# A Mamba layer gated by a mixture of experts: dt and u staged four partitions apart, and the last sequence reordered

### Which function is being tuned?

```python
xn = layernorm(x)
# branch 1: selective state space, 16 states per channel
h = layer_norm(xn, ln_g, ln_b);  proj = h @ in_proj_w.T      # x, z, dt_raw, res, B, C, sg
xc = silu(causal_conv4(x) + conv_b);  dt = softplus(dt_raw);  A = -exp(A_log)
# u below is dt * xc
state[t] = exp(dt[t] * A) * state[t-1] + dt[t] * xc[t] * B[t]   # 128 channels x 16 states
y[t] = sum_states(state[t] * C[t]) + xc[t] * D
s[t] = mean_channels(state[t] * sigmoid(sg[t]))
y = group_norm(y, 8 groups) * silu(z)                         # over the channels and all tokens
s_out = concat(y, s) @ out_proj_w.T + res + xn
# branch 2: 16 experts, two per token, and 2 shared ones
g = top2(softmax(xn @ centroids.T + expert_biases))
f = xn + sum_e g[e] * (xn @ Wr[e].T + br[e]) + shared(xn)
out = x + s_out * silu(f)
```

### What does the change do?

dt and u of one sequence now share a tile of single depth, `duv`, that the next sequence overwrites. The first four pairs are broadcast from it as before. For each later pair one copy puts its 16 rows of dt and u into every fourth partition of a staging tile (partitions 32 to 95, four slots), and one transfer broadcasts the 4 KB rows, dt and u together, to the pair's buffer. The gate rows and the expert biases move to spare partitions of that tile. The queue's order changes: the next sequence's gates are written before the spread of step 6, and that step's spreads come after the gate spreads. In the last sequence the z projection and its sigmoid, and the previous sequence's output product, are done some steps earlier. In the tail the y sums come before the last mean and the residual and z products; the matmuls that fill gaps there go, and 12 are added in the first sequence.

```diff
-        dtv = sb("dtv", [128, 2 * L])
-        uv = sb("uv", [128, 2 * L])
+        duv = sb("duv", [128, 2, L])
+        dtv, uv = duv[:, 0, :], duv[:, 1, :]
+        staged = sb("staged", [128, 2, L])
...
+        g_rows = staged[0:E, 0, :]
+        br = staged[0:E, 1, 0:D]
...
+        du_sp = sb("du_sp", [128, RING, 2, L])
+        dt_sp, u_sp = du_sp[:, :, 0, :], du_sp[:, :, 1, :]
...
-                rows = src[32 * j + w:32 * j + 32:2, slot(n)].unsqueeze(1)
-                eng.dma_start(dst[:, P % RING, :], rows.to_broadcast([PC, PS, L])).then_inc(
...
+            def stage(P):
                 eng.wait_ge(S["dtv_rdy"], P // NP + 1)
                 eng.wait_ge(S["uv_rdy"], P // NP + 1)
+                if P >= 2 * RING:
+                    eng.wait_ge(S[f"du_in{P % RING}"], 16 * (P // RING - 1))
+                eng.dma_start(staged[32 + P % RING:96:4, :, :], channels(P, slice(0, 2))).then_inc(
+                    S[f"staged{P % RING}"], 16)
+
+            def spread_du(P):
+
+                eng.wait_ge(S[f"staged{P % RING}"], 16 * (P // RING))
+                eng.wait_ge(S["da_rdy"], 2 * (P - RING + 1))
+                eng.wait_ge(S["db_first"], P - RING + 1)
+                eng.wait_ge(S["db_second"], P - RING + 1)
+                rows = staged[32 + P % RING:96:4, :, :].rearrange("p k t -> p (k t)").unsqueeze(1).to_broadcast(
+                    [PC, PS, 2 * L])
+                eng.dma_start(du_sp[:, P % RING, :, :].rearrange("p k t -> p (k t)"), rows).then_inc(
+                    S[f"du_in{P % RING}"], 16)
...
-                if 0 < P < PAIRS - RING:
-                    spread_dt(P + RING)
-                    spread_u(P + RING)
...
-                if p == 6 and b < B - 1:
+                if p == 6 and after:
                     gates_to_dram(b + 1)
+                if p < 4 and P:
+                    spread_du(P + RING)
+                if p < 3 and P:
+                    stage(P + RING + 1)
+                if p == 5 and after:
+                    stage(P + 3)
+                    stage(P + 4)
...
+                if p == 5 and after:
+                    spread_du(P + 3)
+                if p > 4 and after:
+                    spread_du(P + 4)
+                    stage(P + 5)
...
             def softplus(n):
...
-                if n > 1:
-                    pool.wait_ge(S["da_rdy"], 2 * NP * (n - 1))
-                    pool.wait_ge(S["uv_rdy"], n - 1)
-                tt("dtv_rdy", dtv[:, slot(n)], spp[:, :], sp[:, :], ALU.add)
+                for P in range(n * NP - RING, n * NP):
+                    pool.wait_ge(S[f"staged{P % RING}"], 16 * (P // RING))
...
+                tt("dtv_rdy", dtv, spp[:, :], sp[:, :], ALU.add)
...
             pair_mean(b, NQ - 1, 0)
+            first_of_last_sums()
+            last_sum()
+            pair_mean(b, NQ - 1, 1).then_inc(S["means_done"], 1)
             pe.wait_ge(S["o1_rdy"], b)
             pe.wait_ge(S["xg_rdy"], PAIRS)
...
-            first_of_last_sums()
+            pe.matmul(work[:, HALVES[0]], w_res, h_last[:, HALVES[0]], start=True, stop=False)
+            gn_mean(b)
+            pe.matmul(xn_ps[:, HALVES[1]], w_res, h_last[:, HALVES[1]], start=True, stop=False)
+            gn_spread(b)
...
-            pair_mean(b, NQ - 1, 1).then_inc(S["means_done"], 1)
-            last_sum()
             pe.wait_ge(S["sv_rdy"], B)
...
-            gn_mean(b)
-            keep_clock(3, da_ps)
-            gn_spread(b)
-            keep_clock(5, da_ps)
```

More of the change, by code:

```diff
@@ L75, in mamba_moe @@
         wsum = sb("wsum", [128, D])
-        br = sb("br", [E, D])
         warm = sb("warm", [128, L // 2], BF16)
@@ L105, in mamba_moe @@
         c_row = sb("c_row", [128, 2, 2, L])
-        g_rows = sb("g_rows", [E, L])
+        g_rows = staged[0:E, 0, :]
+        br = staged[0:E, 1, 0:D]
         bc_rows = sb("bc_rows", [64, L])
@@ L157, in mamba_moe @@
         half_t = o3[:, 0:D]
-        dt_sp = sb("dt_sp", [128, RING, L])
-        u_sp = sb("u_sp", [128, RING, L])
+        du_sp = sb("du_sp", [128, RING, 2, L])
+        dt_sp, u_sp = du_sp[:, :, 0, :], du_sp[:, :, 1, :]
         db = sb("db", [128, DBR, 2, L])
@@ L185, in mamba_moe @@
         pe_z zl_rdy sz_e sz_l sz_rdy zs_rdy pe_sg sg_e sg_l sgs_rdy pe_b0 b_row_rdy pe_b1 pe_c c_row_rdy c_last_rdy bc_rows_rdy bc_out b_in b1_in b1_rdy c_in pe_u0 u0_rdy
-        dt_in0 dt_in1 dt_in2 dt_in3 u_in0 u_in1 u_in2 u_in3
+        staged0 staged1 staged2 staged3 du_in0 du_in1 du_in2 du_in3 dt_in0 dt_in1 dt_in2 dt_in3 u_in1 u_in2 u_in3
         da_rdy db_first db_second scan_done hc_rdy last_hc_dve last_hc_pool means_done sums_done
@@ L204, in hcols, with wait_spread @@
             return slice(n % KEEP * XP + KW - 1, (n % KEEP + 1) * XP)
+        def wait_spread(eng, P, part):
+            if P < RING:
+                eng.wait_ge(S[f"{part}_in{P}"], 16)
+            else:
+                eng.wait_ge(S[f"du_in{P % RING}"], 16 * (P // RING))
         block = ctx.enter_context(nc.Block())
@@ L220, in _ @@
             eng.dma_start(wr[:, :, :], w_r).then_inc(S["wr_in"], 16)
[L221 to L226, removed]
-                rows = src[32 * j + w:32 * j + 32:2, slot(n)].unsqueeze(1)
-                eng.dma_start(dst[:, P % RING, :], rows.to_broadcast([PC, PS, L])).then_inc(
-                    S[f"{name}_in{P % RING}"], 16)
-            def spread_dt(P):
+            eng.dma_start(br, b_r).then_inc(S["br_in"], 16)
@@ new lines, in channels, with spread_first_dt, spread_first_u @@
+            def channels(P, part):
+                w, j = divmod(P % NP, NQ)
+                return duv[32 * j + w:32 * j + 32:2, part]
+            def spread_first_dt(P):
+                eng.wait_ge(S["dtv_rdy"], 1)
+                eng.dma_start(dt_sp[:, P, :], channels(P, 0).unsqueeze(1).to_broadcast([PC, PS, L])).then_inc(
+                    S[f"dt_in{P}"], 16)
+            def spread_first_u(P):
+                eng.wait_ge(S["uv_rdy"], 1)
+                eng.dma_start(u_sp[:, P, :], channels(P, 1).unsqueeze(1).to_broadcast([PC, PS, L])).then_inc(
+                    S[f"u_in{P}"], 16)
@@ L254, in gates_to_dram @@
                 eng.wait_ge(S["g_rows_rdy"], n + 1)
-                eng.dma_start(gates[n], g_rows[:, :]).then_inc(S["gates_out"], 16)
+                eng.dma_start(gates[n], g_rows).then_inc(S["gates_out"], 16)
             def spread_gates(G):
@@ L288, in _ @@
             for P in range(RING):
-                spread_dt(P)
+                spread_first_dt(P)
             for P in range(1, RING):
-                spread_u(P)
+                spread_first_u(P)
+            stage(RING)
             gates_to_dram(0)
-            spread_dt(RING)
-            spread_u(RING)
+            stage(RING + 1)
+            spread_du(RING)
             for G in range(GR):
@@ L298, in _ @@
                 b, p = divmod(P, NP)
-                if p == 4 and b < B - 1:
+                after = b < B - 1
+                if p == 4 and after:
                     rows_to_dram(b + 1)
-                if 0 < P < PAIRS - RING:
-                    spread_dt(P + RING)
-                    spread_u(P + RING)
-                if p == 4 and b < B - 1:
-                    spread_rows(b + 1)
-                if p == 6 and b < B - 1:
-                    gates_to_dram(b + 1)
-                if p == 7 and b < B - 1:
+                if p == 6 and after:
+                    gates_to_dram(b + 1)
+                if p < 4 and P:
[5 more added lines that the diff above has]
+                    stage(P + 4)
+                if p == 7 and after:
                     for G in expert_pairs(b, 6):
                         spread_gates(G + GR)
-                if p != 6 or b == B - 1:
+                if p != 6 or not after:
                     for G in expert_pairs(b, p):
@@ L314, in _ @@
                             spread_gates(G + GR)
+                if p == 4 and after:
+                    spread_rows(b + 1)
+                if p == 5 and after:
[3 more added lines that the diff above has]
+                    stage(P + 5)
                 if P == 3:
@@ L393, in input_product @@
             def input_product(P):
-                dve.wait_ge(S[f"u_in{P % RING}"], 16 * (P // RING + (P % RING > 0)))
+                wait_spread(dve, P, "u")
                 dve.wait_ge(S["b1_rdy"], P // NP) if P >= NP else dve.wait_ge(S["pe_b1"], 1)
@@ L541, in _ @@
             dve.wait_ge(S["sp_ln"], 1)
-            inc(dve.tensor_tensor(dtv[:, 0:L], spp[:, :], sp[:, :], ALU.add), "dtv_rdy")
+            inc(dve.tensor_tensor(dtv, spp[:, :], sp[:, :], ALU.add), "dtv_rdy")
             ln_stats(3)
@@ L549, in _ @@
             dve.wait_ge(S["xc_rdy"], 1)
-            inc(dve.tensor_tensor(uv[:, 0:L], dtv[:, 0:L], xc[:, 0:L], ALU.mult), "uv_rdy")
+            inc(dve.tensor_tensor(uv, dtv, xc[:, 0:L], ALU.mult), "uv_rdy")
             exp_sum(0)
@@ L561, in _ @@
             b = B - 1
-            s_sum(b)
             y_sum(b)
@@ L565, in _ @@
```

(90 more changed lines are left out.)

### Where does the old version spend its time?

The page is one execution under the profiler, slowest core; times in us unless marked ns, Lnnn a source line. Parts: engine busy times, 40 slices in busy tenths (PEclk is TensorE's granted clock), DMA queues, the critical chain, the costliest instruction groups (busy, mean ns, idle before and its releaser), DMA issues.

```text
span 198.2 us, 2601 instructions
## 1 busy us (share of the span) xinstructions
PE 167.3 (84%) x656; PEld 68.5 (35%) x656; DVE 161.1 (81%) x291; ACT 122.8 (62%) x228; POOL 153.2 (77%) x114
## 2 busy tenths in 40 slices
PE   7898778968758999999879998799689656999963
PEld 5552534322222444333335342233122223333341
DVE  2478879779579999999796999999886999976253
ACT  3769895957548777788957496787235223396010
POOL 1021499699977989999789999999799966968900
PEclk9999999999969999999999999999969999999995
DMA  5788999997999899959996999599959999000101
GB/s 144 238 285 193 228 192 263 250 247 188 286 329 230 294 246 246 251 125 262 285 269 177 301 282 307 139 263 269 256 134 293 299 324 349 31 0 2 53 0 53
DMA packets 20334, 42.54 MB, mean 215 GB/s; under 512 B 2352, under 2 KB 5056, under 8 KB 20192
## 3 DMA queue, kind: packets, MB, share of 16 engines
q1 hardware_dynamic: 20320, 42.38, 78.3%
HBM read 24.48 MB, written 1.38 MB: 130 GB/s over the span
## 4 chain that ended last, share of the span: by engine, by line
DVE 15%; PE 15%; DMA 12%; issue 7%; SPq 4%; POOL 2%; ACT 2%; DVEq 0%; POOLq 0%
DMA g_bc<-gates 8%; PE f_ps L1111 6%; DVE xg L428 5%; DMA gates<-g_rows 4%; DVE hs L417 4%; PE s_ps L1120 2%; DVE db L399 2%; PE y_ps L1141 2%; SPq L228 2%; POOL hc L894 1%; SPq L264 1%; PE y_ps L1160 1%; DVE yv L436 1%; DVE gst L447 1%; ACT sf_t L584 1%
## 5 line engine op out<-in xcount | busy, mean ns | idle before, releaser
L1111 PE MATMUL f_ps<-xg,wr 128*128 128x512 f32 x128 | 64.3, 632 | 20.5 <-DVE xg L428 20.5
L894 POOL TENSOR_TENSOR hc<-hs,c_row 128x1024 f32<-128x1024 f32 (+1 forms) x32 | 74.6, 2332 | 4.7 <-DVE hs L417 4.6
L417 DVE TENSOR_TENSOR_SCAN hs<-da_ps,db 128x512 f32<-128x512 f32 x64 | 74.6, 1207 | 3.6 <-ACT da_ps L584 3.2
L584 ACT ACTIVATE da_ps<-dt_sp,a_neg 128x512 f32<-128x512 f32 x64 | 42.4, 681 | 20.3 <-DVE hs L417 20.1
L894 POOL TENSOR_TENSOR db<-u_sp,b_row 128x512 f32<-128x512 f32 x31 | 39.6, 1277 | 10.8 <-DMA u_sp<-uv 10.2
L428 DVE TENSOR_TENSOR xg<-g_bc,xn_ps 128x1024 f32<-128x1024 f32 x32 | 38.2, 1203 | 11.1 <-DMA g_bc<-gates 11.0
L1111 PEld LDWEIGHTS f_ps<-xg,wr 128*128 128x128 f32 x128 | 23.1, 194 | 58.7 <-DVE xg L428 35.8
L399 DVE TENSOR_TENSOR db<-u_sp,b_ps 128x512 f32<-128x512 f32 x31 | 21.0, 678 | 0.0
L1120 PE MATMUL s_ps<-hs,cst 128*32 128x512 f32 x128 | 17.9, 604 | 0.0
L1141 PE MATMUL y_ps<-hc,cst 128*32 128x512 f32 x124 | 15.8, 612 | 0.0
L1080 PE MATMUL s_ps<-hpad,wx 128*128 128x512 f32 x24 | 11.1, 605 | 0.5 <-ACT hpad L584 0.5
(11 more groups left out here) (174 smaller groups left out, 239.9 us busy)
## 6 DMA issues: line engine op xcount, KB each, us to landing
g_bc<-gates SPq DMA_DIRECT2D x32, 512.0 KB, 7.2
dt_sp<-dtv SPq DMA_DIRECT2D x32, 256.0 KB, 8.1
u_sp<-uv SPq DMA_DIRECT2D x31, 256.0 KB, 7.9
c_row<-bc SPq DMA_DIRECT2D x6, 256.0 KB, 4.8
x_tok<-in_x SPq DMA_DIRECT2D x4, 256.0 KB, 7.7
wr<-in_w_r SPq DMA_DIRECT2D x1, 1024.0 KB, 8.7
x_ch<-in_xT SPq DMA_DIRECT2D x4, 256.0 KB, 8.7
b_row<-bc SPq DMA_DIRECT2D x3, 256.0 KB, 3.8
```

What stands on the lines that cost most here:

```text
L417: inc(dve.tensor_tensor_scan(hs[:, P % RING, k, :], da_ps[:, k * L:(k + 1) * L], db[:, P % DBR, k, :], 0.0, ALU.mult, ALU.add), "scan_done")
L584: act.activation(dst, src, func, **kw).then_inc(S[name], 1)
L894: pool.tensor_tensor(dst, a, b, op).then_inc(S[name], 1)
L1111: mm = pe.matmul(f_ps[:, :], wr[:, e, :], xg[:, G % XG, k, :], start=False, stop=(e == E - 1))
```

### What were the times without the change?

| | |
|---|---|
| time, median of 2 runs | 200.99 us (199.42 to 202.55) |
| profiled execution: its own time, its span | 199.99 us, 198.2 us |
| TensorE, VectorE busy | 167.3 us (84%), 161.1 us (81%) |
| GpSimd, ScalarE busy | 153.2 us (77%), 122.8 us (62%) |
| DMA queue q1 | 20,320 packets, 42.38 MB, 78.3% of 16 engines' span |
| dt spreads, u spreads, gate spreads | x32, x31 of 256 KB, x32 of 512 KB; 8.1, 7.9, 7.2 us from issue to landing |
| the chain that ended last, largest links | gate spreads 8%, expert products 6%, gated inputs 5%, gates to DRAM 4% |

### Faster or slower?

Change in run time: +5.3%.

The kernel became slower: 209.11 us (median of 11 runs, 206.53 to 212.41) against 199.5 us for the kernel before (ten runs; the 200.99 us further up are the first two), a ratio of 1.0527 with a 95% interval of 1.0446 to 1.0609. I had forecast 191.5 us. The profiled execution took 208.94 us, its span is 207.1 us.

A forecast was written before the change was run, and what follows sets the result against it. From about 20 to 165 us the DMA engines were taken as the bound, with VectorE and GpSimd soon the limit. The sum was 201.0 - 7 (VectorE's waits) - 2.5 (the end) = 191.5 us, range 183 to 200.

The forecast's parts named there:

- Longer packets: On the DMA queue, dt and u in packets twice as long: up to 0.7 us saved for each of 28 pairs.
- The staging copy: On the DMA queue: a copy added for each of the 28 joined transfers, taken as 32 KB each.
- The strongest way to the other side: On the in-order queue: spreads wait for copies as late as 8.75 us, gates held back, about 207 us; slower by over 2% 0.13.
- Seven of the 11.0 us: On VectorE: of its 11.0 us of waits for the broadcast gates, 7 us taken as the gain.
- 2.5 us at the end: In the tail: residual product and last mean move behind the y sums, into group norm gaps; 2.5 us off the path.
- The sum: Whole kernel: 201.0 us less 7 for VectorE's waits and 2.5 at the end, 191.5 us.

The follow-up runs named there:

- engines' part alone: Kernel before with only the last sequence's and tail's new order and the changed gap filling matmuls, dt and u spread as before: 194.80 us, ratio 0.974.

### Why was the prediction wrong?

The main cause: the new route of dt and u (staging copies, joined transfers, the queue's order) costs 7.9% of the time before, about 15.7 us, and the new order of the engines' work gives back 2.6%, about 5.2 us. With the engines' part alone the kernel took 194.80 us, a ratio of 0.974; with everything 209.11 us, 1.0527. The way between, by ratios times 199.5 us, step by step:

| step | ratio | us |
|---|---|---|
| engines' part alone | 0.974 | |
| dt and u start and are waited for together | 0.9955 | +4.3 |
| one transfer of 4 KB packets in place of two of 2 KB | 1.02 | +4.9 |
| the queue's new order | 1.0142 | -1.2, within the intervals |
| staging copies and the wait for them, with spreads from rows four apart and a tile of single depth | 1.0527 | +7.7 |

Point by point:

- **Longer packets were to save up to 0.7 us of the queue's time per pair, 18 us in all: this is the step that failed.** (28 times the 0.67 us that the two rates give is nearer 19.) I read the rate from two stretches of the trace, 246 GB/s where dt, u and gates were moved and 292 where mostly gates were, and put the difference down to packet length. Tried without copies, with joint start and joint wait kept, it went the other way: with one transfer of 4 KB packets the kernel took 202.30 us (1.02), with two of 2 KB 197.56 (0.9955), and the packet time per DMA engine was 161.2 against 152.7 us. In the changed kernel, where the packets are read from the staged rows, that time is 152.2 us against 155.2 before, 3 us less and not 18, and even this became no time: the queue stood still for its copies.
- **The staging copy was counted only as 32 KB more: this step failed with it.** It is 64 KB by the list of DMA issues, and it costs in two ways. The spreads stood 65.8 us behind it on the in-order queue, where it takes 3.7 us to land. And it loads the DMA engines: with the copies issued but not waited for the kernel took 208.37 us, against 202.90 without any. Which of the two weighs more in the change is open: with the copies issued one pair earlier two runs took 202.3 and 202.8 us, which speaks for the wait, but two took 208.8 and 209.6, at a granted TensorE clock of 0.916 against 0.949 and 0.966.
- **The strongest way to the other side was named rightly, and slower by over 2% was given a chance of 0.13.** In it each spread waits for its copy on the one queue, with the copy as late as the 8.75 us of the gates write: 207 us. The kernel took 209.11. The trace shows that wait, but the agreement of the price is luck: the copies landed in 3.7 us, and about half of the 7.9% is not theirs, since without any copies the kernel stays 4.0% above the engines' part alone.
- **Seven of the 11.0 us that VectorE waits for gates were to go.** 5.5 us went, but through the queue's new order, and they came back as other waits. ScalarE and VectorE, which did not wait for dt and u before, now wait 14.8 and 10.2 us for them, and GpSimd 20.5 instead of 10.2. With separate transfers in the new order the gates cost VectorE 1.3 us, and dt and u cost ScalarE and VectorE 5.1 and 5.0; in the old order these two engines never wait for dt or u, joined or not. Joining has its own price: the transfers start only when both buffers are free and are used only when both have landed, and that alone is 2.1%.
- **2.5 us at the end was the right sign in the wrong place.** The gain of 5.2 us lies in the last sequence before the tail (pairs 24 to 31: 41.1 us before, 35.3 with the engines' part alone); the tail itself is as long as it was (17.4 and 17.7 us). A 2.91 us wait of VectorE's for the previous sequence's output product, just ahead of the last scan, is gone.
- **The sum had no term for TensorE's clock.** From 20 to 190 us its mean is 0.98 before and 0.93 after: behind the longest stall, 6.15 us idle, it is 0.50 for five us, and the matmuls of one pair of experts take 3.78 us instead of 1.88. What the lower clock adds to the stalls was not measured by itself.

The Trainium skill, on the page "SBUF — State Buffer", section "Door 1: The DMA port swizzle", says that DMA bandwidth depends on how many of the 16 ports the partitions reach; by its map rows two apart in one block of 32 partitions reach 8, and every fourth partition from 32 to 95 reaches all 16. The traces agree in sign: with the same copies and the same 44.22 MB the packet time per DMA engine was 168.4 us where the spreads read rows two apart, and 152.2 us where they read the staged rows. That isn't a clean test, since in the second the queue also waits for the copies and is less full. And it only brings the load back to about where the kernel before already was, 155.2 us.

### What carries over to other kernels?

A copy that makes the next transfer cheaper is a link in a chain if both go through one in-order queue: price it with the landing time of a small transfer among the others of that stretch, not with its bytes, and do not take its load on the DMA engines for nothing: here 28 copies that nobody waited for cost 5.5 us. A new order of the queue can move a wait rather than remove it, so look at all who wait. A rate read from two stretches with different traffic isn't the effect of packet length; try the packet length alone before building a stage for it. And when one change has a part for the queue and one for the engines, time them apart: here a gain of 2.6% lay hidden under a loss of 7.9%.

### What was unexpected of the hardware?

- Broadcasting 16 rows of SBUF to 128 partitions (source rows two apart) in one transfer of 4 KB packets was dearer than in two transfers of 2 KB packets: 161.2 against 152.7 us of packet time per DMA engine over the kernel, for the same bytes, and the kernel took 1.02 against 0.9955 of the time before.
- A 64 KB copy among these transfers took 3.7 us to land where the queue waited for it, and 7.5 us where it did not and the DMA engines were fuller (80.9% of the span against 73.5%).
